# Macaron transformer, two layers: the first attention tile projected between down tiles, early tiles and loads reordered

## The diff under test

- Attention's first tile (t = 0): k0, k1, q0, q1, v0, v1 are projected by TensorE behind down tiles 6, 7, 9, 10, 14 and 15 of the last group of phase 0, into the two single banks (6 and 7). ScalarE's exponential and logarithm follow in its queue behind the normalization of the tile before, VectorE's two steps behind its residuals, and the DMA transposes of k and q stand among those of the normalized tiles. Buffers move so that they don't overlap what is still read, and the load of Wo is issued behind two memsets.
- Phase 0: VectorE's statistics and normalization of tiles 8 to 15 come earlier by one or more units; the turns of tiles 8 to 11 follow units 8 to 11 instead of 9 to 12. Tile 12 is normalized beside unit 12 and tiles 13 to 15 beside down tiles 0 to 2, while their turns stay behind down tiles 0 to 3.
- Phases 0, 2 and 3: six down tiles instead of eight stand ahead of the three quads. Sums and differences of XT are made earlier, in phase 1 too, and the first quad waits for them product by product.
- Last phase: chunks 1, 2 and 3 of the weights are loaded each after one more transpose of the probabilities (d_pt), instead of all four at once.

```diff
-SLAB = (((6144, 8192), (10240, 12288), (14336, 16384)),
+SLAB = (((8192, 6144), (10240, 14336), (12288, 16384)),
...
-QT, KT, QTK, KTK, V65 = 8192, 10240, 12288, 14336, 16384
+QT, KT, QTK, KTK, V65 = 8192, 9216, 10240, 11264, 12288
+LSET = 6176
...
-STEPS = [(s, 0) for s in ("k0", "k1", "q0", "q1", "v0", "v1")]
+
+STEP0 = ("k0", "k1", "q0", "q1", "v0", "v1")
+BEHIND0 = {6: "k0", 7: "k1", 9: "q0", 10: "q1", 14: "v0", 15: "v1"}
+STEPS = []
...
+    EARLY = (6, 0, 6, 6)
+
     def ffn_order(f):
 
 
         for j in range(12):
             yield (0, j // 2, j % 2) if f == 1 else (0, j % 6, j // 6)
-        if f != 1:
-            for i in range(8):
-                yield 0, i
+        for i in range(EARLY[f]):
+            yield 0, i
         for p in range(3):
             yield 0, p, 1, "q"
-        for i in range(0 if f == 1 else 8, NTL):
+        for i in range(EARLY[f], NTL):
...
-            return (None, None, 4, 5, 6, 7, None, None, None, 8, 9, 10, 11)[NUNIT[0][w]]
+            return (None, None, 4, 5, 6, 7, None, None, 8, 9, 10, 11, None)[NUNIT[0][w]]
...
-        e.wait_ge(S["v_bs"], 10 * f + (10 if g else 8))
+        if g:
+            e.wait_ge(S["v_bs"], 10 * f + 10)
         for s in range(2):
             ffn_freed(e, f, use + s)
             m2(s).then_inc(S["p_m2"], 1)
             m5(s).then_inc(S["p_m5"], 1)
             if k:
                 e.wait_ge(S["v_w2"], 2 * k - 1 + s)
+            if n == 0:
+                e.wait_ge(S["v_bs"], 10 * f + 4)
             m1(s).then_inc(S["p_m1"], 1)
+        if n == 0:
+            e.wait_ge(S["v_bs"], 10 * f + 8)
...
                 pe_down(e, f, use, w)
+                if f == 0 and w[0] == 3 and w[1] in BEHIND0:
+                    pe_proj(e, BEHIND0[w[1]], 0)
...
+        if t == 0 and kind in STEP0:
+            return 6 + STEP0.index(kind) % 2
...
+            s = STEP0.index(kind)
+            if s < 2:
+                e.wait_ge(S["v_w2"], 42)
+            else:
+                e.wait_ge(S["v_sp"], s - 1)
+            return
...
-        for i, kind in enumerate(("k0", "k1", "q0", "q1", "v0", "v1")):
-            proj(kind, 0)
         for t in range(15):
             proj("k0", t + 1)
+            if t == 0:
+                e.wait_ge(S["v_res"], 63)
...
-            if f == 0 and NUNIT[0][w] in (1, 7, 12):
+            if f == 0 and NUNIT[0][w] in (1, 6, 11):
 
                 for i in range(4):
-                    act_rs(e, {1: 4, 7: 8, 12: 12}[NUNIT[0][w]] + i)
+                    act_rs(e, {1: 4, 6: 8, 11: 12}[NUNIT[0][w]] + i)
...
                 act_apply(e, 16 * (FLN[f] + 1) + i)
+                if f == 0 and BEHIND0.get(i + 1, "v")[0] != "v":
+                    act_ex(e, BEHIND0[i + 1], 0)
+                    act_ln(e, BEHIND0[i + 1], 0)
...
-        for i, kind in enumerate(("k0", "k1", "q0", "q1")):
-            ex(kind, 0)
-            ln(kind, 0)
...
+            if f == 0:
+                for k in (i - 1, i):
+                    if BEHIND0.get(k, "v")[0] != "v":
+                        (dve_fin if k < i else dve_mn)(e, BEHIND0[k], 0)
...
-            if un in (4, 5, 6, 7, 9, 10, 11, 12):
-                i = un + (4 if un < 8 else 3)
+            if 3 <= un <= 6 or 8 <= un <= 11:
+                i = un + (5 if un < 7 else 4)
                 e.wait_ge(SX[i], 16)
                 dve_stats(e, i)
-            if un in (8, 9):
-                dve_apply(e, 2 * un - 8)
-                dve_apply(e, 2 * un - 7)
-            if 6 <= un <= 8:
-                dve_sum_x(e, f, 0, un - 6)
+            if un in (7, 8, 9, 10, 12):
+                dve_apply(e, min(un + 1, 12))
+            if un in (5, 6, 7):
+                dve_sum_x(e, f, 0, un - 5)
             if un >= 8:
...
-            if 7 <= un <= 9:
-                dve_sum_x(e, f, 0, un - 7)
-            elif un == 10:
-                dve_sum_x(e, f, 1, 0)
-            elif un == 11:
-                dve_sum_x(e, f, 1, 1)
-                dve_sum_x(e, f, 1, 2)
-            elif un == 12:
-                dve_diff_x(e, f, 1, 0)
-                dve_diff_x(e, f, 1, 1)
+            if 5 <= un <= 7:
+                dve_sum_x(e, f, 0, un - 5)
+            elif 8 <= un <= 10:
+                dve_sum_x(e, f, 1, un - 8)
+            elif un >= 11:
+                dve_diff_x(e, f, 1, un - 11)
...
-        if f == 0 and i < 4:
-            dve_apply(e, 12 + i)
-        j = i - 4 if f == 0 else i - 1
-        if 0 <= j < 3:
-            dve_sum_x(e, f, 1, j)
-        if f == 0 and i == 7:
+        if f == 0 and i < 3:
+            dve_apply(e, 13 + i)
+        if f == 0 and i == 4:
+            dve_sum_x(e, f, 1, 0)
+            dve_sum_x(e, f, 1, 1)
+        elif f == 0 and i == 5:
+            dve_sum_x(e, f, 1, 2)
             dve_diff_x(e, f, 1, 0)
             dve_diff_x(e, f, 1, 1)
-        elif f and i in (4, 5):
-            dve_diff_x(e, f, 1, i - 4)
-        if i in ((8, 9) if f == 0 else (6, 7)):
-            dve_diff_x(e, f, 0, i % 2)
+        elif f and i < 3:
+            dve_sum_x(e, f, 1, i)
+        elif f and i < 5:
+            dve_diff_x(e, f, 1, i - 3)
+        if i in (8, 9) if f == 0 else i in (5, 6):
+            dve_diff_x(e, f, 0, i - (8 if f == 0 else 5))
...
+                    if h:
+                        e.wait_ge(S["d_pt"], 16 * (12 + h))
...
+        e.wait_ge(S["v_hs"], 21)
+        e.memset(u(SBD, 1040), 0.0).then_inc(S["o_const"], 1)
+        e.wait_ge(S["p_dn"], 56)
+        e.memset(ap3(U, UW, V65 + 64, [[1040, 2], [130, 8], [1, 1]]), 1.0).then_inc(S["o_ones"], 1)
         e.wait_ge(S["p_dn"], 64)
         pool_weight(e, WO, "wo", "w_o")
-        e.wait_ge(S["v_hs"], 21)
-        e.memset(u(SBD, 1040), 0.0).then_inc(S["o_const"], 1)
-        e.memset(ap3(U, UW, V65 + 64, [[1040, 2], [130, 8], [1, 1]]), 1.0).then_inc(S["o_ones"], 1)
...
-        turns(16, 29)
-        for t in range(-1, 16):
+        turns(16, 24)
+        turn_k(0)
+        turns(24, 27)
+        turn_q(0)
+        turns(27, 29)
+        for t in range(16):
```

More of the change, by code:

```diff
@@ L451, in step_freed @@
             e.wait_ge(S["v_wo"], 2 * t3 + int(k[1]) + 1)
+    def pe_proj(e, kind, t):
+        w, sem = {"k": (WK, "w_k"), "q": (WQ, "w_q"), "v": (WV, "w_v")}[kind[0]]
+        half = int(kind[1])
+        step_freed(e, kind, t)
+        e.wait_ge(S[sem], 16 if sem == "w_v" else 32)
+        x_there(e, 16 + t)
+        for dc in range(8):
+            m = e.matmul(bank(step_bank(kind, t)),
+                         XT[:, dc * T + t * 128:dc * T + t * 128 + 128],
+                         u(w + dc * 1024 + half * 512, 512), start=dc == 0, stop=dc == 7)
+        m.then_inc(S["p_v" if kind[0] == "v" else "p_q"], 1)
     def pe_l0(e):
         def proj(kind, t):
[L456 to L465, removed]
+            pe_proj(e, kind, t)
         def wo(kind, t):
@@ L484, in scores @@
             for k, pr in enumerate(GROUPS[g]):
-                o = (t % 2) * 1024 + pr * 128
+                o = (t % 2) * LSET + pr * 128
                 for par in range(2):
@@ L508, in heads @@
                 o = k * 132
-                e.matmul(bank(6 + m3 % 2)[:, o:o + 130], u(QT + (t % 2) * 1024 + pr * 128, 128),
+                e.matmul(bank(6 + m3 % 2)[:, o:o + 130], u(QT + (t % 2) * LSET + pr * 128, 128),
                          u(SBD + pr * 130, 130), start=True, stop=False,
@@ L518, in heads @@
                     m = e.matmul(bank(3)[:, k * 129:k * 129 + 129],
-                                 u(KTK + (t % 2) * 1024 + pr * 128, 128), u(v, 129),
+                                 u(KTK + (t % 2) * LSET + pr * 128, 128), u(v, 129),
                                  start=True, stop=True)
             m.then_inc(S["p_os"], 1)
-        for i, kind in enumerate(("k0", "k1", "q0", "q1", "v0", "v1")):
-            proj(kind, 0)
         for t in range(15):
             proj("k0", t + 1)
+            if t == 0:
+                e.wait_ge(S["v_res"], 63)
             scores(t, 0)
@@ L788, in act_ffn, with act_ex, act_ln, act_vev @@
                 act_apply(e, 16 * (FLN[f] + 1) + i)
+                if f == 0 and BEHIND0.get(i + 1, "v")[0] != "v":
+                    act_ex(e, BEHIND0[i + 1], 0)
+                    act_ln(e, BEHIND0[i + 1], 0)
+    def act_ex(e, kind, t):
+        q = 4 * t + KQ[kind]
+        e.wait_ge(S["p_q"], q + 1)
+        if q >= 3:
+            e.wait_ge(S["v_sp"], q - 2)
+        else:
+            e.wait_ge(S["v_hs"], 21)
+        e.activation(tmp(q % 3), bank(step_bank(kind, t)),
+                     AF.Exp).then_inc(S["a_ex"], 1)
+    def act_ln(e, kind, t):
+        q = 4 * t + KQ[kind]
+        e.wait_ge(S["v_mn"], q + 1)
+        a = tmp(q % 3)
+        e.activation(a, a, AF.Ln, bias=1.0).then_inc(S["a_ln"], 1)
+    def act_vev(e, kind, t):
+        half = int(kind[1])
+        e.wait_ge(S["p_v"], 2 * t + half + 1)
+        if t == 0:
+            e.wait_ge(S["p_dn"], 56)
+        if t >= 2:
+            e.wait_ge(S["p_os"], 3 * t - 3)
```

(39 more changed lines are left out.)

## The computation

```python
def reference(x, L0..., L1...):            # x: (8, 2048, 1024)
    x = x + 0.5 * ffn(layernorm(x), L0_ffn)       # phase f=0
    x = x + linear_attn(layernorm(x), L0_attn)    # 16 heads of 64, causal
    x = x + 0.5 * ffn(layernorm(x), L0_ffn)       # f=1
    x = x + 0.5 * ffn(layernorm(x), L1_ffn)       # f=2
    x = x + softmax_attn(layernorm(x), L1_attn)   # one head of 1024
    x = x + 0.5 * ffn(layernorm(x), L1_ffn)       # f=3
    return x

def ffn(x, w):                             # hidden 3072, integer weights / 127
    return (silu(x @ wg.T) * (x @ wu.T)) @ wd.T

def linear_attn(x):                        # phi(a) = softplus(a) + 1e-6
    q, k, v = phi(x @ Wq.T), phi(x @ Wk.T), x @ Wv.T
    # kv += k v^T, z += k; out = (q kv) / (q z + 1e-6); then out @ Wo.T
```

## The kernel as it stood

| | us |
|---|---|
| median of 3 runs | 2606.04 (2605.65 to 2606.24) |
| the profiled execution, its own time | 2609.9 |
| its span, slowest core (core 7) | 2608.4 |
| spans of the eight cores | 2591.0 to 2608.4 |
| TensorE busy | 2516.6 (96%) |
| VectorE busy | 1631.3 (63%) |
| ScalarE busy | 633.9 (24%) |

### One profiled run, no edit

The page is one execution under the profiler, slowest core; times in us unless marked ns, Lnnn a source line. Parts: engine busy times, 40 slices in busy tenths (PEclk is TensorE's granted clock), DMA queues, the critical chain, the costliest instruction groups (busy, mean ns, idle before and its releaser), DMA issues.

```text
span 2608.4 us, 36686 instructions; the slowest of 8 cores (2591.0 to 2608.4 us)
## 1 busy us (share of the span) xinstructions
PE 2516.6 (96%) x12384; PEld 1143.0 (44%) x12384; DVE 1631.3 (63%) x2248; ACT 633.9 (24%) x1090; POOL 74.5 (3%) x130
## 2 busy tenths in 40 slices
PE   6799999979999999999999999999999999999999
PEld 3344444434444444444444444444444444444444
DVE  5576566847776766666766666683244346666665
ACT  4212111444443111112611211251121121121120
POOL 0000000000000000000000000000000000000000
PEclk9899999989999999999999999999999999999999
DMA  8042212763336522324514322354011352432213
GB/s 204 1 73 49 41 33 41 119 91 60 65 62 86 77 39 39 41 33 57 94 18 68 49 41 33 43 92 60 17 25 33 65 87 50 67 49 41 33 25 129
DMA packets 204193, 151.92 MB, mean 58 GB/s; under 512 B 171248, under 2 KB 171376, under 8 KB 204016
## 3 DMA queue, kind: packets, MB, share of 16 engines
q0 software_dynamic: 30384, 90.19, 23.2%
q1 hardware_dynamic: 173632, 59.40, 11.5%
HBM read 189.41 MB, written 8.39 MB: 76 GB/s over the span
## 4 chain that ended last, share of the span: by engine, by line
PE 87%; DMA 3%; DVE 3%; issue 3%; ACT 2%; SPq 1%; DVEq 0%; ACTq 0%; POOLq 0%
PE P L329 39%; PE P L393 23%; PE P L462 5%; PE P L651 4%; PE P L639 4%; PE P L303 2%; PE P L312 2%; PE P L580 2%; PE P L616 2%; PE P L473 1%; DMA U<-U 1%; PE P L595 1%; DMA U<-gu_h 1%; SPq L1456 1%; DMA R<-x 1%
## 5 line engine op out<-in xcount | busy, mean ns | idle before, releaser
L393 PE MATMUL P<-U 128*128 128x512 bf16 x3072 | 676.3, 383 | 8.6 <-DVE U L1024 8.6
L329 PE MATMUL P<-XT,U 128*128 128x512 bf16 x2688 | 623.3, 380 | 9.4 <-DVE XT L951 7.2
L329 PE MATMUL P<-U 128*128 128x512 bf16 x2016 | 478.2, 380 | 1.3 <-ACT U L748 0.8
L393 PEld LDWEIGHTS P<-U 128*128 128x128 bf16 x3072 | 302.8, 99 | 377.6 <-issue 22.7
L1032 DVE SCALAR_TENSOR_TENSOR R<-P,R 128x1024 f32<-128x1024 f32 x256 | 311.4, 1217 | 249.1 <-PE P L393 249.1
L329 PEld LDWEIGHTS P<-XT,U 128*128 128x128 bf16 x2688 | 262.6, 98 | 330.2 <-issue 16.4
L329 PEld LDWEIGHTS P<-U 128*128 128x128 bf16 x2016 | 193.6, 98 | 245.2 <-issue 28.3
L744 ACT ACTIVATE SS<-P 128x512 f32<-128x512 f32 x168 | 100.3, 597 | 688.2 <-PE P L329 680.0
L1018 DVE TENSOR_TENSOR SS<-P,SS 128x1024 f32<-128x1024 f32 x168 | 204.8, 1223 | 62.9 <-PE P L329 62.9
L1010 DVE TENSOR_TENSOR U<-U,P 128x1024 bf16<-128x1024 bf16 x84 | 102.6, 1222 | 187.3 <-PE P L329 184.5
L462 PE MATMUL P<-U,XT 128*128 128x512 bf16 x768 | 181.6, 387 | 3.0 <-DVE U L1144 2.5
(11 more groups left out here) (93 smaller groups left out, 1646.1 us busy)
## 6 DMA issues: line engine op xcount, KB each, us to landing
U<-gu_h POOLq DMA_DIRECT2D x96, 512.0 KB, 7.8
U<-dn_h POOLq DMA_DIRECT2D x16, 1536.0 KB, 14.1
R<-x SPq DMA_DIRECT2D x16, 512.0 KB, 18.0
y<-R SPq DMA_DIRECT2D x16, 512.0 KB, 2.6
U<-wk_h POOLq DMA_DIRECT2D x2, 1024.0 KB, 8.7
U<-wv_h POOLq DMA_DIRECT2D x1, 2048.0 KB, 23.8
U<-wo_h POOLq DMA_DIRECT2D x1, 2048.0 KB, 18.3
U<-wv_h POOLq DMA_DIRECT2D x2, 1024.0 KB, 9.7
```

The source lines that it names most:

```text
L329: m = e.matmul(out, u(w0 + dc * 128, 128), mov(dc), start=start and dc == 0, stop=stop and dc == 3, skip_group_check=True)
L393: m = e.matmul(pr[:, half * 512:half * 512 + 512], u(hid(f, h, b) + (i % 4) * 128, 128), u(WD[f] + h * 1024 + half * 512, 512), start=h == ...
```

## Forecast, written ahead of the run

The prediction took TensorE to bound the kernel, so only its waits and slow stretches could be saved: 18 (early phase) + 3 (second feed-forward) + 2 (attention start) + 6 (last phase) = 29 us, giving 2577 us, range 2562 to 2593.

## On the chip

The kernel now needs 1.3% less time.

| | before | after |
|---|---|---|
| time, median | 2606.14 us (2605.65 to 2606.46, 4 runs) | 2572.58 us (2572.19 to 2573.89, 4 runs) |
| span of the slowest core, profiled execution | 2608.4 us (core 7) | 2572.3 us (core 4) |
| TensorE busy | 2516.6 us | 2495.7 us |
| VectorE busy | 1631.3 us | 1631.2 us |

The change makes the kernel 33.6 us faster, a ratio of 0.9872 (95% interval 0.9855 to 0.9889).

What follows compares the result with a forecast made beforehand.

Steps and rivals of the forecast that it cites:

- Early turns: Early phase, first four down tiles: VectorE normalizing one tile earlier cuts 7.08 us per tile to about 3.2, saving 15.6 us.
- Six down tiles ahead of the quads instead of eight: Early phase: quads start with products needing no differences, so the 3.9 us wait mostly goes, within the phase's 18 us.
- Chunks of the last phase one by one: Last phase: four chunk loads beside one transpose cost TensorE 5.4 us; one by one none, clock stays up: 6 us saved.
- The second feed-forward: Second feed-forward: the other wait for differences, 3.3 us, goes: 3 us saved.
- the attention start: Attention start: the 7.3 us wait for turned k and q goes, but much is paid back: 2 us saved.
- the first trap: Attention start: first turn takes 13.9 us beside weight loads; first k projection, ready near 498.6, waits until 506.4.
- The strongest case for slower: Interleaved first tile locks three engines at six projections, some 5 us each; Wo load meets next turns: 2612 us, chance 0.03.

## Review

### Why the prediction was right on the total and wrong on its largest doubtful part

The forecast was 2577 us, from a sum of 29 us saved; the measured saving was 33.6 us. That they are close is in part luck. By the stretches of the slowest cores, the start of attention came out 16 us worse than forecast (2 us saved, 14.1 lost) and everything else 23 us better (27 us forecast, 50 measured), and these errors nearly cancel.

**Main cause of the gain: TensorE no longer idles ahead of work that was ready or could be made ready, and so keeps its clock.** The work is the same 12384 matmuls; between the profiled executions TensorE's idle time fell by 15.2 us and its busy time by 20.9. Four places gain, and the part that the change is named for, attention's first tile between down tiles, loses: with that tile alone put back the kernel took 2561.2 us, 11.4 less than with the whole change.

- *Early turns, forecast 18 us for the phase: right mechanism.* Before, each of four turns waited for a residual and a normalization, and a down tile's 12 matmuls took 4.29 us at a granted clock of 0.74; after, tiles follow every 3.04 us at a clock of 1.00. The whole stretch of the phase became 23.3 us shorter, which holds the next item's gain in this phase too. With only the four normalizations put back the kernel took 2588.15 us, 15.6 us more, in one execution, and the stretch was 10 to 13 us longer on the cores compared.
- *Six down tiles ahead of the quads instead of eight: missed.* The forecast read this move only as a way to start quads earlier. In truth the first down tile behind the quads multiplies the last quad's result, and TensorE waited 2.9 us for it in each of phases 0, 2 and 3, with slower matmuls behind the waits of phases 2 and 3 (22.57 instead of 20.72 us for eight tiles). Two tiles that need nothing of the quads now fill it. With eight put back the kernel took 2586.1 us, 13.5 us more: 4.5 us a phase on the average. The row was on the page before (down tiles waiting 8.6 us on VectorE's L1024), unused.
- *Chunks of the last phase one by one, forecast 6 us: right, a little small.* With four loads at once, one transpose took 16.7 us, and the wait and the slower clock behind it cost 7.5 us in all (2580.1 us with them put back together). The slower matmuls, in the kernel before 9.66 instead of 6.91 us for 32 behind a wait of 5.4, are the likely part that the forecast of 6 left too small.
- *The second feed-forward, forecast 3 us: 5.7 us in the trace.* The wait of 3.4 us for the differences went, and the 56 matmuls behind it take 12.09 instead of 13.93 us. No run isolates it.

Added up, 15.6 + 13.5 + 7.5 + 5.7 less the 11.4 us lost are 30.9 of the 33.6 us, or 25 to 28 if the first term is taken from the stretches (10 to 13 us); the rest is not placed.

**The step that failed: the attention start, forecast 2 us saved, measured 14.1 us lost.** The forecast did see the first trap: the turn of the first normalized tile takes 14 us beside the loads of Wq and Wv, and the first k projection waits for it; it measured 15.3 us, with 9.4 us of idle TensorE and 8 matmuls in 3.57 instead of 1.73 us behind it. It then put the first scores at about the same distance from the last down tiles' start as before. They came at 68.1 us instead of 65.3, a loss of 2.8. What it did not follow was the step behind them. Wo can be loaded only when the last down weights are used up, so its 2 MB, some 18 us, begin at 521.7, while the first attention step is under way. A transpose begun at 524.1 took 16.4 us beside it. ScalarE's next normalization waits for that transpose (8.98 us idle) and in its queue stands ahead of the exponential of k; VectorE waits for the exponential, and TensorE's heads wait 14.8 us for VectorE. Before, the same load met the last turns of normalized tiles ahead of the step (one of 10 us stood in the chain), and the heads' longest wait was 3.4 us on the slowest core. All of TensorE's waits between 440 and 620 us come to 32.6 us after and 16.8 before.

How much belongs to what: with the load cut to an eighth the kernel took 2566.2 us, 6.4 less, and the attention start was 10 us shorter, so the meeting of load and transpose is the larger part. With the first tile put back behind the down tiles the kernel took 2561.2 us and the start was as before (442.7 us from group 2's down tiles to phase 1 in the median of six cores, against 441.7 before and 457.3 with the whole change). The rest, some 5 us, is not isolated by a run; the waits that remain with the load cut are the likely place: 7.2 us for the first turn and 2.6 us of a down tile for VectorE's residual. Moving the two normalizations behind the step gained nothing (2574.8 us): the wait went to the product with Wo, whose turn stands behind theirs in SyncE's queue.

The strongest case for slower, all engines in lockstep at six projections and the Wo load on top, was right in its second half but not in its size: it added 35 us to the forecast of 2577, and the measured loss was 14 us, against 50 us gained elsewhere. Its first half, some 5 us lost at each of the six projections, did not come: TensorE waited 9.4 us at the first and not at the other five.

The Trainium skill, "DMA: Bandwidth & Descriptors", section "Issuing engines are not separate DMA queues", says that transfers started by different engines run on the same 16 DMA engines and interleave. This case's traces agree as far as a duration can show it: GpSimd's Wo load and SyncE's transpose have different issuers, and the transpose took 16.4 us beside the load, against a median of 3.4 us for the five transposes of that size issued between 490 and 560 us, this one among them.

### What to carry to other kernels

When work is moved forward into a gap, follow it to the first in-order queue that it shares with slow transfers, and ask which load will then meet which transpose: the cost may come one step behind the place that was mended. Where a stage consumes what the stage just ahead of it made, keep a few pieces of older work to put between; two down tiles were worth some 4.5 us each time. A short idle of TensorE has to be priced with the slower matmuls that may follow: behind a wait of 2.9 us eight down tiles took between 20.88 and 23.83 us instead of 20.72, so the clock's part was anything from 0.2 to 3.1 us.

### What the runs showed of the hardware

- The clock does not have to fall at the first wait. With the early normalizations put back, the down tile that began at 85.70 still took 2.60 us although TensorE had waited twice, and the one at 98.18 took 4.29. In the kernel before, which had also waited at the turns of the units just ahead, the tile at 79.40 took 4.29 already on the slowest core, while on cores 0 and 3 the first tile there still took 2.60.
- A DMA transpose of 128 x 1024 bf16 takes 3 to 4 us alone (3.30 us at 552.73 in the kernel after, 3.12 us with two normalizations moved behind the step) and four times that or more beside large loads: 13.9 and 15.3 us beside Wq and Wv, 16.4 us beside Wo. One of 128 x 2048 took 17.7 us in the kernel before, and 16.7 us with the chunks put back together, beside four loads of 512 KB.
